# First loads, warm-up matmuls and bias split at the start of a two-layer attention kernel

## What was changed

The first tile's columns of the transposed input are loaded ahead of the rest, which gets its own semaphore. Tile 0 takes its bias from a one-row copy. The two biases are loaded once, spread over 128 partitions with eight values each; VectorE splits them there, and the parts go to DRAM and come back as the three rows of 1,024. TensorE multiplies ones by ones twelve times before it waits for the loads, and ScalarE does one exp of a column of ones.

```diff
         BR = 96
-        bias = spare[0:BR, 3072:4096]
-        bias_parts = [R4[0:BR, 2560 + 512 * k:3072 + 512 * k].bitcast(BF16) for k in range(3)]
+        first_bias = R3[0:1, 0:3 * D]
+        bias_col, bias_left = R4[:, 6656:6664], R4[:, 6664:6672]
+        bias_parts = R4[:, 6672:6684].bitcast(BF16).rearrange("p (k n) -> p k n", k=3)
...
+        bias_split = nc.dram_tensor("bias_split", (3, 4 * D), BF16, kind="Internal").ap()
...
-            load(xT[:], kcv(t["xT"]), "stage_a")
+            load(xT[:, :, 0:P], kcv(t["xT"])[:, :, 0:P], "stage_a")
             load(wqkv0[:], kcv(t["L0_Wqkv"]), "stage_a")
-            load(bias[:, 0:3 * D], t["L0_bqkv"].unsqueeze(0).broadcast_to([BR, 3 * D]), "stage_a")
-            load(bias[:, 3 * D:4 * D], t["L0_bout"].unsqueeze(0).broadcast_to([BR, D]), "stage_a")
-
-            sp.wait_ge(loaded["stage_a"], 64)
+            load(first_bias, t["L0_bqkv"].unsqueeze(0), "stage_a")
+            load(bias_col[0:BR, :], t["L0_bqkv"].rearrange("(p n) -> p n", p=BR), "stage_a")
+            load(bias_col[BR:P, :], t["L0_bout"].rearrange("(p n) -> p n", p=P - BR), "stage_a")
+            load(xT[:, :, P:T], kcv(t["xT"])[:, :, P:T], "stage_b")
+            sp.wait_ge(sg("bias_split"), 1)
+            sp.dma_start(bias_split.rearrange("k (p n) -> p k n", p=P), bias_parts).then_inc(sg("bias_split"), 16)
+            sp.wait_ge(loaded["stage_b"], 16)
             load(ctxT, kcv(t["ctxT"]), "ctx")
             load(wkk, kcv(t["WkT"]), "ctx")
             load(wvv, kcv(t["WvT"]), "ctx")
+            sp.wait_ge(sg("bias_split"), 17)
+            for k in range(3):
+                load(bias_rows[32 * k:32 * k + 1, :], bias_split[k:k + 1, :], "stage_b")
             load(X[:], t["x"].rearrange("(t p) n -> p t n", p=P), "misc")
...
-            pe.wait_ge(loaded["stage_a"], 64)
             pe.wait_ge(sg("consts_on_chip"), 1)
+            busy(12, 7)
+            pe.wait_ge(loaded["stage_a"], 80)

             def qkv(i):
                 wait(pe, sg("qkv_copied"), i)
+                if i == 1:
+                    pe.wait_ge(loaded["stage_b"], 64)
...
-                        m = mm(o, ones[0:1, :], bias[0:1, b], False, True)
+                        m = mm(o, ones[0:1, :], first_bias[:, b], False, True)
                     else:
-                        pe.wait_ge(sg("bias_split"), 1)
                         m = mm(o, ones_rows, bias_rows[:, b], False, True)
...
-            act.wait_ge(loaded["stage_a"], 64)
+            act.wait_ge(sg("consts_on_chip"), 1)
+            act.activation(small[:, 475:476], ones[:, 0:1], ACT.Exp)
+            act.wait_ge(loaded["stage_a"], 80)
...
-            dve.wait_ge(loaded["stage_a"], 64)
-            left = R3[0:BR, 0:1024]
-            link(dve.tensor_copy(bias_parts[0], bias))
-            link(TT(left, bias, bias_parts[0], ALU.subtract))
-            link(dve.tensor_copy(bias_parts[1], left))
-            link(TT(bias_parts[2], left, bias_parts[1], ALU.subtract))
-            for k in range(3):
-                link(dve.tensor_copy(bias_rows[32 * k:32 * k + 1, :], bias_parts[k][32 * k:32 * k + 1, :]))
-            dve.nop().then_inc(sg("bias_split"), 1)
+            dve.wait_ge(loaded["stage_a"], 80)
+            link(dve.tensor_copy(bias_parts[:, 0, :], bias_col))
+            link(TT(bias_left, bias_col, bias_parts[:, 0, :], ALU.subtract))
+            link(dve.tensor_copy(bias_parts[:, 1, :], bias_left))
+            TT(bias_parts[:, 2, :], bias_left, bias_parts[:, 1, :], ALU.subtract).then_inc(sg("bias_split"), 1)
```

More of the change, by code:

```diff
@@ L163, in build @@
         loaded = {n: sem("ld_" + n) for n in (
-            "stage_a", "ctx", "qk0", "ropes", "consts", "ffn", "l1", "moe", "moe2", "misc", "masks", "xw", "xctx", "moe_w")}
+            "stage_a", "stage_b", "ctx", "qk0", "ropes", "consts", "ffn", "l1", "moe", "moe2", "misc", "masks", "xw", "xctx", "moe_w")}
         ch_v, ch_s, ch_p = sem("ch_v"), sem("ch_s"), sem("ch_p")
```

## What the kernel has to compute

```python
def _L0_attn_ref(x, W_qkv, b_qkv, W_out, b_out):
    D_MODEL, NUM_HEADS, D_K = 256, 16, 16
    B, S, _ = x.shape
    qkv = (jnp.einsum('bsd,de->bse', x, W_qkv) + b_qkv).reshape(B, S, NUM_HEADS, 3 * D_K)
    q, k, v = (qkv[..., :D_K], qkv[..., D_K:2 * D_K], qkv[..., 2 * D_K:])
    scores = jnp.einsum('bshd,bsgd->bshg', q, k) / np.sqrt(D_K)
    attn = jax.nn.softmax(scores, axis=-1)
    context = jnp.einsum('bshg,bsgd->bshd', attn, v).reshape(B, S, NUM_HEADS * D_K)
    return jnp.einsum('bsd,de->bse', context, W_out) + b_out

x = _layernorm(x + _L0_attn_ref(x, L0_attn_W_qkv, L0_attn_b_qkv, L0_attn_W_out, L0_attn_b_out), axis=-1)
# five more sub-layers follow: cross attention, a quantized FFN, attention, cross attention, experts
```

## Baseline

| | us |
|---|---|
| median of three runs | 908.48 (904.2 to 910.05) |
| the profiled execution, its own time | 907.82 |
| its span in the profile | 906.0 |
| VectorE busy, whole span | 678.7 (75%) |
| TensorE busy, whole span | 777.0 (86%) |
| four first loads issued on the sync queue at | 0.72, 1.22, 1.71, 2.22 |
| first projection matmul starts | 9.12 |
| VectorE's first product starts | 19.00 |
| VectorE idle from | 14.45 to 19.00 |

### One profiled run, no edit

The page is one execution under the profiler, slowest core; times in us unless marked ns, Lnnn a source line. Parts: engine busy times, 40 slices in busy tenths (PEclk is TensorE's granted clock), DMA queues, the critical chain, the costliest instruction groups (busy, mean ns, idle before and its releaser), DMA issues.

```text
span 906.0 us, 13805 instructions
## 1 busy us (share of the span) xinstructions
PE 777.0 (86%) x4418; PEld 500.7 (55%) x4418; DVE 678.7 (75%) x1304; ACT 477.1 (53%) x828; POOL 256.4 (28%) x241
## 2 busy tenths in 40 slices
PE   5686886779999998999997999998899998999880
PEld 2455664435555555555555545684555555577670
DVE  4999999569888889999886458854788887344225
ACT  0021111228878877788783475725788884322220
POOL 0615426352555570024300446301000000000304
PEclk9899999889999999999999998999999999999995
DMA  8301101441232142110104100037511110000323
GB/s 271 114 6 42 46 1 46 171 145 41 65 105 74 63 121 99 35 39 27 39 14 136 50 1 1 12 98 259 173 58 54 54 44 1 1 1 7 127 96 96
DMA packets 50899, 64.18 MB, mean 71 GB/s; under 512 B 4320, under 2 KB 42432, under 8 KB 50592
## 3 DMA queue, kind: packets, MB, share of 16 engines
q1 hardware_dynamic: 49792, 61.44, 20.7%
q0 software_dynamic: 768, 2.10, 0.7%
q10 hardware_dynamic: 288, 0.00, 0.0%
HBM read 40.46 MB, written 19.92 MB: 67 GB/s over the span
## 4 chain that ended last, share of the span: by engine, by line
PE 59%; DVE 20%; ACT 10%; issue 7%; POOL 2%; DMA 2%; ACTq 0%; SPq 0%; POOLq 0%; DVEq 0%
PE psum L574 40%; PE psum L788 15%; ACT R L1205 5%; DVE R L248 4%; DVE R L1485 4%; DVE R L256 4%; ACT R L1090 3%; PE psum L810 2%; POOL R L2051 1%; ACT xT_s L1090 1%; DVE X L1457 1%; POOL slot_in L2046 1%; PE psum L1000 1%; DMA R<-in_L_bout 1%; DVE X L1445 1%
## 5 line engine op out<-in xcount | busy, mean ns | idle before, releaser
L1205 ACT ACTIVATE R<-R,negm 128x1024 f32<-128x1024 f32 (+4 forms) x256 | 213.5, 852 | 28.3 <-DVE negm L1557 15.7
L788 PE MATMUL psum<-ident_s,R 128*128 128x128 f32 x1344 | 192.6, 276 | 24.5 <-ACT R L1090 13.5
L788 PEld LDWEIGHTS psum<-ident_s,R 128*128 128x128 f32 x1344 | 155.8, 141 | 70.8 <-ACT R L1205 44.7
L1090 ACT ACTIVATE R<-psum 128x512 f32<-128x512 f32 (+3 forms) x273 | 140.5, 521 | 91.8 <-PE psum L574 46.7
L1570 DVE COPY R<-psum 128x512 f32<-128x512 f32 (+1 forms) x192 | 122.9, 640 | 3.8 <-PE psum L788 3.6
L574 PE MATMUL psum<-qks 96*128 96x512 bf16 (+3 forms) x384 | 115.5, 357 | 3.4 <-DVE R L1746 1.8
L574 PE MATMUL psum<-R,vst 128*32 128x512 f32 x768 | 102.1, 604 | 0.0
L1977 POOL COPY vst<-R 128x128 f32<-128x128 f32 (+2 forms) x64 | 18.0, 283 | 295.3 <-PE psum L574 232.9
L1560 DVE CUSTOM_DVE_ANT_0 R<-psum,R 128x1024 f32<-128x1024 f32 x64 | 77.9, 1220 | 19.1 <-issue 11.5
L574 PEld LDWEIGHTS psum<-qks 96*128 96x128 bf16 x384 | 32.5, 98 | 81.6 <-DVE negm L1560 51.7
L574 PE MATMUL psum<-R,ident_s 128*128 128x256 f32 x256 | 58.8, 389 | 16.6 <-DVE R L256 8.5
(11 more groups left out here) (285 smaller groups left out, 1281.4 us busy)
## 6 DMA issues: line engine op xcount, KB each, us to landing
qks<-q_parts SPq DMA_DIRECT2D x64, 96.0 KB
qks<-k_parts SPq DMA_DIRECT2D x32, 192.0 KB
R<-in_W SPq DMA_DIRECT2D x2, 2048.0 KB, 8.1
qks<-k_parts SPq DMA_DIRECT2D x32, 96.0 KB
q_parts<-R SPq DMA_DIRECT2D x7, 384.0 KB, 2.6
R<-in_ctxT SPq DMA_DIRECT2D x1, 2048.0 KB, 9.3
R<-in_attn_mask SPq DMA_DIRECT2D x1, 2048.0 KB, 8.8
q_parts<-R SPq DMA_DIRECT2D x7, 256.0 KB, 3.0
```

The source lines that it names most:

```text
L788: m = pe.transpose(ps[bank][:, k * P:k * P + P], prob_of(p, j)[:, (k0 + k) * P:(k0 + k) * P + P], ident[:])
L1090: return act.activation(o, i, ACT.Copy)
L1205: act.activation(prob_of(p, j)[:, 0:w], tneg[j % 4][:, 0:w], ACT.Exp, bias=negm[:, j % 4:j % 4 + 1], scale=-1.0).then_inc(sg("exped"), 1)
```

## On the chip

New time over old: 0.9937, so faster.

| | before | changed |
|---|---|---|
| median of 11 runs, us | 908.13 (901.28 to 914.33) | 901.54 (899.06 to 903.8) |
| ratio to before | | 0.9937 (95% interval 0.9908 to 0.9965) |
| span of the profiled execution, us | 906.0 | 902.0 |
| its own time, us | 907.82 | 903.8 |

A forecast was written before the change was run, and what follows sets the result against it. VectorE was taken to bound the first sub-layer, so only its first product's start counts. Loads 3 us plus projection 4.4 us made 7.4, less 0.4 given back: 7 us, to 901.5 us, between 897.5 and 906.5.

The forecast's parts named there:

- What sets the pace: First sub-layer: VectorE, busy 14.95 of 16.00 us in a tile's stretch, bounds it, so its first product's earlier start counts.
- The loads, 3 us: Before the first projection: with less loaded first, all five loads are there at about 6 us instead of 9.12.
- The projection, 4.4 us: First projection: twelve matmuls of ones raise the clock, so both halves take some 4.6 us instead of 8.95.
- The bias rows of tile 1: Tile 1's projection: they queue behind ctxT, so it starts at about 20 us; VectorE needs it only at about 28.
- The 0.4 us: Tile 1's projection: the loss taken off the gain for its late bias rows and the clock falling in the pause.

## Afterwards

### Why the prediction was right: an earlier first product

The forecast was 901.5 us, within 897.5 and 906.5; measured was 901.54.

- **What sets the pace.** The prediction said that VectorE bounds the first sub-layer, so that only the start of its first product matters. That held: from that product (19.00 us before, 11.78 after) the chain of waits runs on VectorE nearly unbroken to about 150 us, and the lead never fell below its first value there. This earlier start, 7.2 us, is the main cause of the 6.6 us by which the median fell. The kernel before with nothing added but 24 matmuls of ones started that product at 14.51 and took 902.9 us at the median (ratio 0.9919 to 0.9967); one with the ones and the new bias but the old load order started it at 17.20 in its profile and took 908.2 us at the median, about the time of before. This holds for medians and not for each execution: the profiled execution that started its first product at 14.51 took 908.31 us as a whole, and one that started it at 13.77 took 902.26, less than the 903.8 of the changed kernel's.
- **The loads, 3 us.** Right: they were there at 9.12 before and 6.11 after, and at 6.44 and 6.76 in profiles of two further kernels with the same loads. Order and bias are both needed for it: with the whole input first again they came at 8.07, with the broadcast biases again at 8.37.
- **The projection, 4.4 us.** Right in this profile, where it was 4.2: 8.95 us before, 4.73 after, by the clock: four records at 2.93 us before, 1.46 after. The strongest test is the kernel before with 24 matmuls of ones and nothing else: loads at 8.85, projection 4.73 us, first product at 14.51, 902.9 us at the median. But 4.2 us is no fixed price. With the twelve matmuls taken out of the changed kernel the projection took 6.40 us and the median was 904.0; in two executions that differ from each other in nothing before 160 us (the kernel before, and the same with a wait added on GpSimd later on) it took 8.95 and 8.21 us. The clock rises at a different moment each time. The Trainium skill, page "TensorE: Matmul & The Clock Gate", section "What's actually happening", says that "the default state is throttled, and activity releases the throttle", and calls the moment "run-variable"; these rows agree with both.
- **What the prediction missed: the two parts are not a sum.** It added 3 us for loads and 4.4 us for the clock. In the profiles the warm-up paid where it reached the loads. The ones end near 6.4 us, and the loads come at 6.1; in a profile where the loads came 0.61 us after the ones the projection still took 4.7 us. With the input loaded whole the loads came at 8.07, TensorE idled 1.99 us, the clock fell during the projection, which took 8.20 us, and the median was 908.2 us, though three of the twelve executions took 899.1 to 900.7. With the old broadcast biases the gap was 2.89 us and the projection 8.95 us in the profile, the longest of that kernel's executions; its median was 904.1.
- **The bias rows of tile 1.** Right that they come late and that it costs little: the projection of tile 1 waited 9.12 us for them and began at the lower level, and was copied out by 25.6 us, while VectorE was on tile 0 until 27.2. It cost VectorE nothing. The 0.4 us that the forecast took off stood for this and was wrong as a term: this path cost nothing.
- **What stood between 7.2 and 6.6.** Not a small steady loss, as the forecast had it, but larger pieces of both signs; it is luck that the median came within 0.1 us of the forecast. Between the two profiles, which end 4.0 us apart, the lead grew to 9.09 us in tile 1, since VectorE and GpSimd met less there; it fell to 4.86 us by 181 us, since GpSimd's mask instructions, started by a DMA, met three steps in which VectorE splits the first query block into bf16 parts (1.57, 2.60 and 2.82 us instead of 0.69, 0.69 and 1.35). It stood at 5.19 us when the cross attention began (202 us of the kernel before) and fell by another 1.3 us to 3.93 near the end, 1.0 us of it by 646 us; in that last stretch TensorE's granted clock was 0.89 before (634 to 650 us) and 0.79 in the changed kernel (630 to 646 us). That the clock took this 1.0 us was not tested by an edit, but two more profiles bear it out: the kernel before with 24 matmuls of ones and the changed kernel with the whole input loaded first were both granted 0.79 there too (629 to 645 and 630 to 646 us), and both lost 1.0 to 1.1 us of their lead between 624 and 646 us. With GpSimd held back until the split was made, the steps took 0.69 us, but the median stayed at 901.9 us. VectorE then waited 5.84 us for the layer norm's reciprocal deviations, which stand behind the mask work on GpSimd, yet in that profile the first mask step of the cross attention came 3.1 us earlier than in the changed kernel's, and five of the ten executions took 898.1 to 900.1 us, the other five 903.8 to 904.3. So the overlap is real; whether holding GpSimd back gains anything is not shown. The Trainium skill, page "SBUF — State Buffer", section "Who interferes with whom", says that a VectorE instruction with two inputs in SBUF "contends with a GpSimd instruction that reads SBUF". The rows agree in that one side is stretched while the other runs at its length (GpSimd's key mask took 6.07 us beside VectorE's 4.42 us product, and 1.90 us in the kernel before); they do not show the port itself.

What stays open is how the 6.6 us are shared out. Taking one part out of the changed kernel gave medians of 904.0 (ones), 904.1 (bias) and 908.2 us (load order), but the intervals of their ratios to the kernel before (0.993 to 0.9991, 0.9916 to 0.9966, 0.993 to 0.9995) overlap that of the whole change (0.9908 to 0.9965). Nor is it explained that with the ones alone the median fell by 5.4 us where the first product moved by 4.5, while that kernel's profiled execution, 908.31 us, had lost its whole lead by the end. The times of loads, projection and first product come from one profile of each kernel, and they vary between executions. The two kernels without the early input columns or without the small bias also lost the warm-up in their profiles, so they do not price these two parts alone. The exp that ScalarE does ahead of the loads was not tried alone.

### What to carry to other kernels

Find the first instruction of the engine that sets the pace of the opening stage and trace back what it waits for: bytes that the first tile does not need, constants broadcast at full size, and matmuls at the lower clock level all lie on that path here. A warm-up is worth as much as it bridges: size it to end when the loads land, and fit it anew when the loads get shorter. Here twelve matmuls had no margin: their 24 records took 0.22 us each to the last (0.16 on average with 24 matmuls, 48 records in 7.84 us), and the clock rose only as the projection began. In a kernel with unrelated work on GpSimd, a lead of some us won early meets other overlaps later, so compare many executions and not two profiles.

### What was not expected of the hardware

- With 1.99 us of idle time between the ones and the projection the clock fell within 1.0 us of the projection's start (granted 0.89 of 8.00 to 9.10) and stayed at half for 7.2 us of nearly unbroken work (9.10 to 16.30: TensorE busy 7.16 us, granted clock 0.50). TensorE's being busy at the moment did not keep the level.
- In the kernel before, TensorE worked from 9.12 to 18.07 at the lower level all through, and four records that start at 19.01 still took 2.93 us; in the changed kernel with the ones taken out the second half of the first projection, 4 us after its start, was already at the upper one.
- Of the loads, either saving alone (the input's order, the bias's size) brought the landing from 9.12 to 8.1 or 8.4, both together to 6.11 (6.44 and 6.76 in two further profiles): the second saving was worth 1.3 to 2.3 us where the first was worth under 1.1.
